# Routing slots of a mixture-of-experts layer: numbered in two sums, with the gathering and the spreading of slots put in another order

## The chip, the cores and the metric

The kernel runs on one core of a Trainium2 chip. The metric is the device time in microseconds (us) of one execution, as the median of several. Engines are named as in the profile: PE (TensorE), DVE (VectorE), ACT (ScalarE), POOL (GpSimd), SP (SyncE).

## What is computed

The reference runs two transformer layers on x, 2 x 512 tokens of 128 channels: cross attention, a mixture of experts by "expert choice", a second cross attention, and a mixture of 32 small experts by "token choice". The change is in the first mixture:

```python
scores = softmax(xf @ gate_w.T)             # 1024 tokens x 8 experts
vals, idx = top_k(scores.T, 128)            # each expert takes its 128 best tokens
y = xf[idx]                                 # gathered, layer norm
h = gelu(einsum(y, fc1s) + b1s)             # 128 -> 512
out = (einsum(h, fc2s) + b2s) * vals        # 512 -> 128
xf = xf.at[idx].add(out)                    # added back to the tokens
```

## The kernel before

Everything stays in the core's own memory, and each engine has its order of work written out by hand. Tokens stand as T = 8 tiles of 128 (tile t, partition p); there are E0 = 8 experts, and two halves b of 512 tokens. PSUM is used as 8 banks of 512 columns ("bank").

*Threshold.* For each expert a search over the bits of the scores (L672 to L705) finds the 128th largest. PE turns it to bank 6 (L1254). DVE copies it to `thr` (L708) and compares all scores with it: `gteq[:,0]` where a score is above (L710), `gteq[:,1]` where it is equal (L711).

*Slots.* PE counts with matmuls against a triangle and against ones (L1628 to L1639, 25 matmuls) how many tokens above, and above or equal, stand ahead of each token, into bank 7 and bank 6. ACT copies bank 7 to `pre` (L1101). DVE makes `slot` in four linked steps (L714 to L718): the number of a chosen token in its expert's list of 128, shifted by -200, and 0 for a token that is not chosen. A "link" is a semaphore from one DVE instruction to the next. PE then runs `idle_work(6, 5)`, six matmuls (L1260) whose result nobody reads.

*Picks and gathering.* `picks(g, t)` (L725, DVE) compares the slots of tile t with 0..127 for the four experts of group g, which gives one-hot columns. `gather(g, t0, t1)` (L1664, L1665, PE, two matmuls a tile, high and low part of the input) multiplies the tokens with them, into bank 0. ACT scales the result into `ygT` (L1112), in two pieces, the first expert's ahead. `gather_scores` (L1676) and `slot_scores` (L1685) bring the scores into the order of the slots, DVE copies them to `wslot` (L741). The picks of the second group are cut in pieces over rounds 0 to 2 (`SECOND_PICKS`).

*Spreading.* PE turns `slot` (eight transposes, L1254, by halves to banks 6 and 7), ACT copies it to `slotT` (L1106). For expert e and half b, `slots_of(e, b)` (L1695, PE) spreads row e over all partitions into bank 5, the only buffer, and DVE compares it with the partition's number (L735), which gives `pickT`, the one-hot matrix for the way back. slots_of waits until DVE has read bank 5 for the half before.

*Rounds.* Per expert: `first_layer(e)` (L1703, PE), gelu (L1133, ACT), `second_layer(e)` (L1712, L1714, PE), `high_out(e)` (L1124, ACT: the result times the score, rounded), `low_out(e)` (L746, DVE: the rest that rounding left), `scatter(e)` (L1724, L1725, PE, four matmuls over pickT into banks 6 and 7, for which low_out(e) and both halves of pickT must be there). PE's loop runs e from 0 to 9: slots_of(e,0), first_layer(e), slots_of(e,1), scatter(e-2), second_layer(e-1), a piece of the second gathering. DVE's loop runs e from 0 to 7: pickT of half 0, low_out(e-2), pickT of half 1, then a piece of the second group's picks. After the last scatter ACT copies banks 6 and 7 to xnT (L1144), PE turns it back (L1254), DVE adds it to x (L765), and the second layer's norm follows (POOL, L335). POOL waits for the second gathering before it splits the weights of the last layer (L422 to L437).

Of the kernel before, what the change touches and what calls it, by code (L numbers as in the profile page):

```python
# [13 lines left out]
P = 128  # L14
D = 128
B, S = 2, 512
T = B * S // P
# [16 lines left out]
E0, F0 = 8, 512  # L34
FT = F0 // P
CAP = B * S // E0
# [32 lines left out]
NOSLOT = 200.0  # L69
# [3 lines left out]
BF16 = mybir.dt.bfloat16  # L73
I32 = mybir.dt.int32
U8 = mybir.dt.uint8
ALU = mybir.AluOpType
# [23 lines left out]
def build(nc, x_d, ctx2_d, mask_d, watt_d, pack_d, rows_d, gate_d, fc1_d, fc2_d, wout_d, wr_d, rec_d,  # L100
          bd_d, out_d):
    with ExitStack() as ctx:
        def sb(name, shape, dt=F32):
            return ctx.enter_context(nc.sbuf_tensor(name, shape, dt))
# [19 lines left out]
        bank = ctx.enter_context(nc.psum_tensor("bank", [P, 8, 512], F32))  # L124
# [20 lines left out]
        def const(name):  # L145
            return pack[:, PACK[name][0]:PACK[name][1]]
# [45 lines left out]
        onesb = sb("onesb", [P, P], BF16)  # L192
        minusb = sb("minusb", [P, P], BF16)
        trib = sb("trib", [P, P], BF16)
# [29 lines left out]
        cand = sb("cand", [P, 1], I32)  # L224
        thr = sb("thr", [P, E0])
        gteq = sb("gteq", [P, 2, T, E0], BF16)
        pre = sb("pre", [P, T, E0])
        work = sb("work", [P, 3, T, E0])
        slot = sb("slot", [P, T, E0])
# [24 lines left out]
        pad_zero ones_ready sm_filled x1_ready x1T_psum x1T_ready logit_psum lgsub_ready lgexp_ready sc_ready screp_ready srep_psum srep_ready  # L254
        count_ready ok_ready nok_psum delta_ready prefix_ready cand_ready thr_psum gteq_ready pre_psum pre_ready slot_ready
        cleared gsum_psum gsum_ready pick_ready yh_ready yhi_ready ylo_ready res_ready gath_psum ygT_ready wrow_psum wrow_ready w_psum w_ready
# [70 lines left out]
        def _(pool):  # L327
# [14 lines left out]
            pool.memset(onesb[:, :], 1.0).then_inc(Z["consts_ready"], 1)  # L342
            pool.memset(minusb[:, :], -1.0).then_inc(Z["consts_ready"], 1)
            pool.memset(kh[:, :, :, :].bitcast(F32), 1.0).then_inc(Z["pad_zero"], 1)
            pool.memset(ks[:, :, HALF:].bitcast(F32), 0.0).then_inc(Z["pad_zero"], 1)
            pool.memset(smax[:, :, :], 0.0).then_inc(Z["pad_zero"], 1)
            pool.memset(rows[:, :], 0.0).then_inc(Z["cleared"], 1)
            pool.wait_ge(Z["consts_ready"], 4)
            rsqrt()
# [100 lines left out]
        def _(dve):  # L450
            chain = [0]

            def link(ins):

                chain[0] += 1
                ins.then_inc(Z["dve_chain"], 1)
                dve.wait_ge(Z["dve_chain"], chain[0])
# [213 lines left out]
            for k, shift in enumerate(SHIFTS):  # L671
# [35 lines left out]
            dve.wait_ge(Z["thr_psum"], 1)  # L707
            link(dve.tensor_copy(thr[:, :], bank[:, 6, 0:P].rearrange("p (e j) -> p e j", e=E0)[:, :, 0]))  # L708
            tb = thr[:, None, :].broadcast_to([P, T, E0])
            dve.tensor_tensor(gteq[:, 0], sc[:, :, :], tb, ALU.is_gt).then_inc(Z["gteq_ready"], 1)  # L710
            dve.tensor_tensor(gteq[:, 1], sc[:, :, :], tb, ALU.is_equal).then_inc(Z["gteq_ready"], 1)  # L711
            dve.wait_ge(Z["pre_psum"], 2)
            upto = bank[:, 6, 0:T * E0].rearrange("p (t e) -> p t e", t=T)
            link(dve.scalar_tensor_tensor(work[:, 0], upto, float(CAP), gteq[:, 1], ALU.is_lt, ALU.mult))  # L714
            link(dve.tensor_tensor(work[:, 1], work[:, 0], gteq[:, 0], ALU.add))
            dve.wait_ge(Z["pre_ready"], 1)
            link(dve.scalar_tensor_tensor(work[:, 2], upto, float(CAP), pre[:, :, :], ALU.min, ALU.add))
            dve.scalar_tensor_tensor(slot[:, :, :], work[:, 2], -NOSLOT, work[:, 1], ALU.add, ALU.mult)\  # L718
                .then_inc(Z["slot_ready"], 1)
            dve.wait_ge(Z["slot_ready"], 1)  # L720

            def picks(g, t):

                n = E0 // 2
                dve.tensor_tensor(pick[:, t, g * n:(g + 1) * n, :], const("iota")[:, None, :].broadcast_to([P, n, P]),  # L725
                                  slot[:, t, g * n:(g + 1) * n, None].broadcast_to([P, n, P]), ALU.is_equal)\
                    .then_inc(Z["pick_ready"], 1)

            def picks_turned(e):

                for b in range(B):
                    if b and e >= 2:
                        low_out(e - 2)
                    dve.wait_ge(Z["slotb_psum"], 2 * e + b + 1)
                    dve.tensor_scalar(pickT[:, e, b * S:(b + 1) * S], bank[:, 5, :], const("row"), None, ALU.is_equal)\  # L735
                        .then_inc(Z["pickT_ready"], 1)

# [5 lines left out]
            def low_out(e):  # L743

                dve.wait_ge(Z["ohi_ready"], e + 1)
                dve.scalar_tensor_tensor(olo[:, e, :], bank[:, second_bank(e), 0:D], wslot[:, e:e + 1], f32(ohi[:, e, :]),  # L746
                                         ALU.mult, ALU.subtract).then_inc(Z["olo_ready"], 1)

            for t in range(T):
                picks(0, t)  # L750
            for e in range(E0):
                picks_turned(e)
                if e in (1, E0 // 2):
                    slot_scores(2 * e // E0)
                for t in range(*SECOND_PICKS.get(e, (0, 0))):
                    picks(1, t)
            low_out(E0 - 2)
            low_out(E0 - 1)
# [158 lines left out]
        def _(act):  # L917
# [181 lines left out]
            act.activation(warm[:, :], neghalf[:, 0:1], ACT.Gelu_apprx_tanh).then_inc(Z["warm_done"], 1)  # L1099
            act.wait_ge(Z["pre_psum"], 1)  # L1100
            act.copy(pre[:, :, :].rearrange("p t e -> p (t e)"), bank[:, 7, 0:T * E0]).then_inc(Z["pre_ready"], 1)  # L1101
            for b in range(B):
# [149 lines left out]
        def _(pe):  # L1252
# [333 lines left out]
            logits(0)  # L1586
            pe.wait_ge(Z["consts_ready"], 6)
            for part in range(2):
# [21 lines left out]

            pe.wait_ge(Z["consts_ready"], 6)
            pe.wait_ge(Z["x1_ready"], 3)
# [13 lines left out]
            upto = bank[:, 6, 0:T * E0].rearrange("p (t e) -> p t e", t=T)  # L1626
            less = bank[:, 7, 0:T * E0].rearrange("p (t e) -> p t e", t=T)
            pe.matmul(bank[:, 7, 0:T * E0], trib[:, :], gteq[:, 0].rearrange("p t e -> p (t e)"), start=True, stop=False)  # L1628
            for t in range(T):
                ins = pe.matmul(less[:, 0:t + 1, :], minusb[:, :], gteq[:, 0, t, None, :].broadcast_to([P, t + 1, E0]),  # L1630
                                start=False, stop=(t == T - 1))
            ins.then_inc(Z["pre_psum"], 1)
            pe.matmul(bank[:, 6, 0:T * E0], trib[:, :], gteq[:, 1].rearrange("p t e -> p (t e)"), start=True, stop=False)
            for t in range(T - 1):
                n = T - 1 - t
                pe.matmul(upto[:, t + 1:, :], onesb[:, :], gteq[:, 1, t, None, :].broadcast_to([P, n, E0]),
                          start=False, stop=False)
            for t in range(T):
                ins = pe.matmul(upto, onesb[:, :], gteq[:, 0, t, None, :].broadcast_to([P, T, E0]),  # L1639
                                start=False, stop=(t == T - 1))  # L1640
            ins.then_inc(Z["pre_psum"], 1)
            idle_work(6, 5)

# [4 lines left out]
            pe.wait_ge(Z["slot_ready"], 1)  # L1648
            for b in range(B):
                for i in range(TB):  # L1650
                    ins = turn(bank[0:E0, 6 + b, i * P:(i + 1) * P], slot[:, b * TB + i, :])
                ins.then_inc(Z["slotT_psum"], 1)
            pe.wait_ge(Z["ylo_ready"], 1)
            pe.wait_ge(Z["sclo_ready"], 3)
# [73 lines left out]

            gather(0, 0, T)
            for e in range(E0 + 2):  # L1730
                if e < E0:
                    slots_of(e, 0)
                    first_layer(e)
                    slots_of(e, 1)
                if e == E0:
                    second_layer(E0 - 1)
                if e >= 2:
                    scatter(e - 2)
                if e == 0:
                    gather_scores(0)  # L1740
                if e in (1, E0 // 2):
                    slot_scores(2 * e // E0)
                if 1 <= e < E0:
                    second_layer(e - 1)
                gather(1, *SECOND_PICKS.get(e - 1, (0, 0)))
                if e == E0 // 2 - 1:
                    gather_scores(1)
# [272 lines left out]
```

## Time and profile before

| | us |
|---|---|
| median of 3 runs | 255.21 (255.02 to 256.63) |
| profiled execution, its own time | 256.02 |
| profiled execution, span | 254.2 |
| PE busy | 226.4 (89%) |
| DVE busy | 185.9 (73%) |
| ACT busy | 133.4 (52%) |
| POOL busy | 74.8 (29%) |

The time of the profiled execution is 1.8 us above its span, and 0.8 us above the median. Busy shares are means over the whole span; the stage of the change runs from about 95 to 139 us of it. A group in the trace is a source line on an engine; a duration is from an instruction's start to its end, and two instructions in a row can overlap by a little, since the next starts while the last results are written.

### The profile page before, as it was taken

To read this page: it belongs to the slowest core of one execution; us is meant where nothing else is said; L and a number is where in the kernel's file an instruction comes from. 1 tells how busy PE (TensorE), PEld (TensorE's weight loads), DVE (VectorE), ACT (ScalarE), POOL (GpSimd) and SP (SyncE) were. 2 spreads that over 40 slices of the span, in tenths; PEclk is the share of its full clock that TensorE was granted. 3 is DMA by queue.
4 is the path that set the end of the run, shared out by engine and by line. 5 is a ranking of instruction groups with operands and counts; after the bars stand their busy time and mean duration, and the time that the engine had idled before them with its cause. 6 is when DMAs were issued, how large, how long until landed. Compare 5 with 4: busy or idle time off the path is not lost.

```text
span 254.2 us, 3679 instructions
## 1 busy us (share of the span) xinstructions
PE 226.4 (89%) x1209; PEld 156.1 (61%) x1218; DVE 185.9 (73%) x452; ACT 133.4 (52%) x271; POOL 74.8 (29%) x113
## 2 busy tenths in 40 slices
PE   8889999999976649889999798886999999999993
PEld 3446544655543216667687387654888888888871
DVE  2698985954386878584443785899988888888883
ACT  2457577787428802442544447584654555455551
POOL 6244993022160400000760301200334525335000
PEclk9999999999999997999999999999999999999999
DMA  6992000000000000000150000000022131100002
GB/s 228 422 387 98 0 0 1 3 0 0 3 0 0 0 1 3 0 0 3 44 147 21 0 0 3 1 0 0 3 52 72 41 85 44 53 30 0 3 0 83
DMA packets 5144, 11.62 MB, mean 46 GB/s; under 512 B 803, under 2 KB 1923, under 8 KB 4870
## 3 DMA queue, kind: packets, MB, share of 16 engines
q1 hardware_dynamic: 4294, 10.61, 12.5%
q10 hardware_dynamic: 832, 0.78, 1.0%
q8 instruction: 10, 0.16, 0.3%
q14 instruction: 8, 0.07, 0.1%
HBM read 10.87 MB, written 0.52 MB: 45 GB/s over the span
## 4 chain that ended last, share of the span: by engine, by line
PE 69%; DVE 21%; ACT 4%; issue 3%; POOL 1%; DMA 1%; DVEq 0%; ACTq 0%; POOLq 0%
PE bank L1254 6%; PE bank L1831 5%; PE bank L1835 5%; PE bank L1832 5%; PE bank L1387 5%; PE bank L1373 4%; DVE att L673 4%; PE bank L1328 4%; PE bank L1865 3%; PE bank L1868 3%; PE bank L1866 3%; PE bank L1310 3%; PE bank L1846 3%; PE bank L1714 3%; PE bank L1703 2%
## 5 line engine op out<-in xcount | busy, mean ns | idle before, releaser
L1193 ACT ACTIVATE arena_d<-bank,bias 128x512 f32<-128x512 f32 x34 | 23.4, 688 | 31.9 <-PE bank L1835 31.9
L849 DVE SCALAR_TENSOR_TENSOR arena_d<-bank,bias,arena_d 128x512 f32<-128x512 f32 x34 | 25.5, 750 | 9.5 <-ACT arena_d L1193 9.3
L528 DVE TENSOR_REDUCE smax<-bank 128x3 f32<-128x462 f32 (+2 forms) x44 | 25.4, 620 | 5.9 <-PE bank L1328 5.6
L434 POOL CAST arena_b<-rec 128x512 fp32r<-128x512 f32 x17 | 13.4, 788 | 46.7 <-PE bank L1868 46.6
L1831 PE MATMUL bank<-arena_b 128*128 128x512 f32 x68 | 26.8, 394 | 0.1
L1835 PE MATMUL bank<-arena_b 128*128 128x512 f32 x68 | 26.5, 390 | 0.0
L1832 PE MATMUL bank<-arena_b 128*128 128x512 f32 x68 | 26.5, 390 | 0.0
L1000 ACT ACTIVATE arena_c<-bank 128x512 f32<-128x512 f32 x40 | 22.6, 597 | 7.1 <-PE bank L1373 3.3
L863 DVE TENSOR_TENSOR arena_a<-arena_d,arena_a 128x512 fp32r<-128x512 f32 x34 | 23.5, 691 | 0.8 <-ACT arena_a L1200 0.7
L1200 ACT CAST arena_a<-arena_d 128x512 fp32r<-128x512 f32 x34 | 20.8, 612 | 3.4 <-DVE arena_d L858 3.1
L858 DVE TENSOR_TENSOR arena_d<-arena_d,bank 128x512 f32<-128x512 f32 x32 | 21.8, 682 | 0.4 <-PE bank L1846 0.3
L735 DVE TENSOR_SCALAR arena_a<-bank,pack 128x512 fp32r<-128x512 f32 x16 | 12.0, 751 | 13.6 <-remote 7.2
L335 POOL TENSOR_TENSOR rstd<-vareps,neghalf 128x4 f32<-128x4 f32 x8 | 8.1, 1014 | 46.6 <-DVE vareps L476 46.6
L1328 PE MATMUL bank<-arena_a 96*128 96x462 f32 (+3 forms) x64 | 17.7, 358 | 0.4 <-DVE smax L528 0.3
L1373 PE MATMUL bank<-arena_a 100*128 100x512 f32 x40 | 17.7, 468 | 0.0
L1260 PE MATMUL bank<-pack,onesb 128*128 128x512 bf16 x65 | 16.9, 389 | 0.2
L437 POOL TENSOR_TENSOR arena_b<-rec,arena_b 128x384 fp32r<-128x384 f32 x17 | 16.3, 961 | 1.4
L1328 PEld LDWEIGHTS bank<-arena_a 96*128 96x128 f32 x64 | 11.3, 190 | 8.2 <-issue 3.4
L1868 PE MATMUL bank<-arena_a,arena_b 128*128 128x512 f32 x34 | 13.7, 403 | 1.2 <-DVE arena_a L863 1.1
L1831 PEld LDWEIGHTS bank<-arena_b 128*128 128x128 f32 x68 | 12.8, 188 | 3.2 <-issue 0.3
L1835 PEld LDWEIGHTS bank<-arena_b 128*128 128x128 f32 x68 | 12.8, 188 | 2.7
L1832 PEld LDWEIGHTS bank<-arena_b 128*128 128x128 f32 x68 | 12.8, 188 | 2.7
(254 smaller groups left out, 492.8 us busy)
## 6 DMA issues: line engine op xcount, KB each, us to landing
rec<-in_rec SPq DMA_DIRECT2D x17, 257.0 KB, 2.7
arena_d<-in_fc SPq DMA_DIRECT2D x1, 2048.0 KB, 11.0
fc<-in_fc SPq DMA_DIRECT2D x1, 2048.0 KB, 15.4
x<-in_x SPq DMA_DIRECT2D x2, 256.0 KB, 4.4
out<-x SPq DMA_DIRECT2D x2, 256.0 KB, 2.0
watt<-in_watt SPq DMA_DIRECT2D x1, 384.0 KB, 4.3
pack<-in_pack ACTq DMA_DIRECT2D x1, 382.0 KB, 5.8
ctx<-in_ctx ACTq DMA_DIRECT2D x2, 154.0 KB, 7.9
```

What stands on the lines that cost most here:

```text
L528: dve.tensor_reduce(dst, src, AX.X, ALU.max).then_inc(Z["max_done"], 1)
L849: dve.scalar_tensor_tensor(to[:, k % 2, :], bank[:, 2 + k % 2, :], bias[:, u % SPLITS, 1:2], sil[:, k % 2, :], ALU.add, ALU.mult).then_inc ...
L858: dve.tensor_tensor(hh[:, k % 2, :], gu[:, k % 2, :], bank[:, 5 - k % 2, :], ALU.mult)\
L863: dve.tensor_tensor(hlo[:, k % 2, :], hh[:, k % 2, :], f32(hhi[:, k % 2, :]), ALU.subtract)\
L1000: act.activation(pT[:, n % RING, :], bank[:, 3 + n % 2, :], ACT.Exp, scale=float(DH) ** -0.5)\
L1193: act.activation(sil[:, k % 2, :], bank[:, k % 2, :], f, bias=bias[:, STEPS[k][0] % SPLITS, 0:1])\
L1328: return pe.matmul(to, qs[0:3 * QW, cc % QSLOTS, t * P:(t + 1) * P], ks[0:3 * QW, cc, k0:k1], start=True, stop=True)
L1373: pe.matmul(bank[:, 3 + n % 2, :], ks[0:KQ, cc, j * P:(j + 1) * P], qs[0:KQ, cc % QSLOTS, :], start=True, stop=True).then_inc(Z["score_psu ...
L1831: pe.matmul(d, whi[:, r, w], y3hi[:, cs], start=True, stop=False)
L1832: pe.matmul(d, wlo[:, r, w], y3hi[:, cs], start=False, stop=False)
L1835: ins = pe.matmul(d, whi[:, r, w], y3lo[:, cs], start=False, stop=True)
L1868: pe.matmul(d, whi[:, r, w], hlo[:, k % 2, :], start=False, stop=(k == LAST[b]), skip_group_check=True)\
```

## The change

Four edits.

1. The threshold is no longer copied: the comparisons read it from bank 6. The count for "above" now counts the tokens ahead (8 matmuls, into bank 7) and can begin after the first comparison; the count for "equal" (15 matmuls, bank 6) still includes all tokens above. Each is made a slot by one DVE step (`numbered`), and a third step adds the two. ACT's copy `pre`, `thr` and `minusb` with its memset are gone, and the constants' semaphore counts one less.
2. Six filler matmuls ahead of the transposes become four.
3. PE turns the first half of the slots, gathers tile 0, turns the second half, gathers on to tile 4, spreads expert 0's first half, gathers the last three tiles, spreads its second half.
4. In the rounds, the slots of expert e+1 are spread and compared in round e: on PE slots_of(e+1,0) behind first_layer(e) and ahead of the scatter, slots_of(e+1,1) behind second_layer(e-1); on DVE pick_turned(e+1,0) first, then low_out(e-2), slot_scores and picks, then pick_turned(e+1,1).

```diff
             dve.wait_ge(Z["thr_psum"], 1)
-            link(dve.tensor_copy(thr[:, :], bank[:, 6, 0:P].rearrange("p (e j) -> p e j", e=E0)[:, :, 0]))
-            tb = thr[:, None, :].broadcast_to([P, T, E0])
+            tb = bank[:, 6, None, 0:P].rearrange("p t (e j) -> p t e j", e=E0)[:, :, :, 0].broadcast_to([P, T, E0])
             dve.tensor_tensor(gteq[:, 0], sc[:, :, :], tb, ALU.is_gt).then_inc(Z["gteq_ready"], 1)
             dve.tensor_tensor(gteq[:, 1], sc[:, :, :], tb, ALU.is_equal).then_inc(Z["gteq_ready"], 1)
-            dve.wait_ge(Z["pre_psum"], 2)
-            upto = bank[:, 6, 0:T * E0].rearrange("p (t e) -> p t e", t=T)
-            link(dve.scalar_tensor_tensor(work[:, 0], upto, float(CAP), gteq[:, 1], ALU.is_lt, ALU.mult))
-            link(dve.tensor_tensor(work[:, 1], work[:, 0], gteq[:, 0], ALU.add))
-            dve.wait_ge(Z["pre_ready"], 1)
-            link(dve.scalar_tensor_tensor(work[:, 2], upto, float(CAP), pre[:, :, :], ALU.min, ALU.add))
-            dve.scalar_tensor_tensor(slot[:, :, :], work[:, 2], -NOSLOT, work[:, 1], ALU.add, ALU.mult)\
-                .then_inc(Z["slot_ready"], 1)
+
+            def numbered(n):
+                dve.wait_ge(Z["pre_psum"], n + 1)
+                counted = bank[:, (7, 6)[n], 0:T * E0].rearrange("p (t e) -> p t e", t=T)
+                return dve.scalar_tensor_tensor(work[:, n], counted, -NOSLOT, gteq[:, n], ALU.add, ALU.mult)
+
+            numbered(0).then_inc(Z["above_ready"], 1)
+            link(numbered(1))
+            dve.wait_ge(Z["above_ready"], 1)
+            dve.tensor_tensor(slot[:, :, :], work[:, 0], work[:, 1], ALU.add).then_inc(Z["slot_ready"], 1)
...
             for t in range(T):
                 picks(0, t)
+            pick_turned(0, 0)
+            pick_turned(0, 1)
             for e in range(E0):
-                picks_turned(e)
+                if e + 1 < E0:
+                    pick_turned(e + 1, 0)
+                if e >= 2:
+                    low_out(e - 2)
                 if e in (1, E0 // 2):
                     slot_scores(2 * e // E0)
                 for t in range(*SECOND_PICKS.get(e, (0, 0))):
                     picks(1, t)
+                if e + 1 < E0:
+                    pick_turned(e + 1, 1)
...
-            act.wait_ge(Z["pre_psum"], 1)
-            act.copy(pre[:, :, :].rearrange("p t e -> p (t e)"), bank[:, 7, 0:T * E0]).then_inc(Z["pre_ready"], 1)
...
+            def ahead(n, counted):
+
+                pe.matmul(bank[:, (7, 6)[n], 0:T * E0], trib[:, :], gteq[:, n].rearrange("p t e -> p (t e)"),
+                          start=True, stop=False)
+                for t in range(T - 1):
+                    m = T - 1 - t
+                    ins = pe.matmul(counted[:, t + 1:, :], onesb[:, :], gteq[:, n, t, None, :].broadcast_to([P, m, E0]),
+                                    start=False, stop=(n == 0 and t == T - 2))
+                return ins
+
+            pe.wait_ge(Z["gteq_ready"], 1)
+            ahead(0, above).then_inc(Z["pre_psum"], 1)
             pe.wait_ge(Z["gteq_ready"], 2)
...
+            ahead(1, upto)
             for t in range(T):
                 ins = pe.matmul(upto, onesb[:, :], gteq[:, 0, t, None, :].broadcast_to([P, T, E0]),
                                 start=False, stop=(t == T - 1))
             ins.then_inc(Z["pre_psum"], 1)
-            idle_work(6, 5)
+            idle_work(4, 5)
...
-            gather(0, 0, T)
+            gather(0, 0, 1)
+            slots_turned(1)
+            gather(0, 1, 5)
+            slots_of(0, 0)
+            gather(0, 5, T)
+            slots_of(0, 1)
             for e in range(E0 + 2):
                 if e < E0:
-                    slots_of(e, 0)
                     first_layer(e)
-                    slots_of(e, 1)
+                if e + 1 < E0:
+                    slots_of(e + 1, 0)
                 if e == E0:
                     second_layer(E0 - 1)
                 if e >= 2:
...
                 if 1 <= e < E0:
                     second_layer(e - 1)
+                if e + 1 < E0:
+                    slots_of(e + 1, 1)
                 gather(1, *SECOND_PICKS.get(e - 1, (0, 0)))
```

The four transposes of a half have become a function, `slots_turned(b)`, the first call of which stands where both halves were turned before; `pick_turned(e, b)` is one half of the old `picks_turned(e)`, without the low_out inside it.

## Rows read from the trace of the kernel before

**Rows 1.** The page's busy time (share of the span) and instructions by engine.
```profile
PE 226.4 (89%) x1209; PEld 156.1 (61%) x1218; DVE 185.9 (73%) x452; ACT 133.4 (52%) x271; POOL 74.8 (29%) x113
```

**Rows 2.** Chain of waits, 94 to 105 us: start, length, engine, what, line.
```profile
94.99 0.18 DVE thr L708
...
95.61 0.20 PE bank L1628
...
96.45 1.93 PE bank L1260 x6
98.38 1.71 PE bank L1254 x8
...
104.52 1.16 PE bank L1703 x8
```

**Rows 3.** Timeline of DVE, slots and first picks: start, duration, line, operation, [idle before].
```profile
96.49 0.22 DVE L714 SCALAR_TENSOR_TENSOR work<-bank,gteq 128x64 f32<-128x64 f32 x1 [0.94 <-PE bank L1639]
...
97.53 4.91 DVE L725 TENSOR_TENSOR arena_b<-pack,slot 128x512 fp32r<-128x512 f32 x8
```

**Rows 4.** Timeline of DVE and PE, rounds 1 and 2.
```profile
108.69 0.38 PE L1695 MATMUL bank<-arena_c,osb 128*128 128x512 bf16 x1 [0.60 <-DVE arena_a L735]
...
109.11 0.75 DVE L735 TENSOR_SCALAR arena_a<-bank,pack 128x512 fp32r<-128x512 f32 x1 [0.56 <-PE bank L1695]
...
109.84 1.89 DVE L725 TENSOR_TENSOR arena_b<-pack,slot 128x512 fp32r<-128x512 f32 x3
...
111.18 1.05 PE L1703 MATMUL bank<-arena_c,arena_d 128*128 128x128 f32 x8
```

**Rows 5.** Windows: stretch, length, busy by engine (x instructions), granted PE clock, DMA.
```profile
74.00:95.00 21.00, 11.68 (x59) 4.70 (x58) 16.34 (x49) 11.03 (x26) 5.11 (x10) 1.00 0.00 0
93.00:94.00 1.00, 0.02 (x1) 0.00 (x0) 0.91 (x3) 0.00 (x0) 0.00 (x0) 1.00 0.00 0
97.00:98.00 1.00, 1.00 (x4) 0.33 (x3) 0.92 (x3) 0.00 (x0) 0.00 (x0) 0.50 0.00 0
100.00:101.00 1.00, 1.00 (x5) 0.81 (x5) 1.00 (x3) 0.57 (x1) 0.00 (x0) 0.81 0.00 0
```

**Rows 6.** Timeline of all engines, round 6 of the expert loop.
```profile
129.47 0.37 ACT L1124 ACTIVATE arena_e<-bank,wslot 128x128 fp32r<-128x128 f32 x1 [1.29 <-PE bank L1714]
129.48 1.05 PE L1703 MATMUL bank<-arena_c,arena_d 128*128 128x128 f32 x8
129.68 0.75 DVE L735 TENSOR_SCALAR arena_a<-bank,pack 128x512 fp32r<-128x512 f32 x1 [1.48 <-remote]
...
130.35 0.34 DVE L746 SCALAR_TENSOR_TENSOR arena_e<-bank,wslot,arena_e 128x128 fp32r<-128x128 f32 x1
...
130.58 0.38 PE L1695 MATMUL bank<-arena_c,osb 128*128 128x512 bf16 x1
...
130.75 0.19 PEld L1724 LDWEIGHTS bank<-arena_a,arena_e 128*128 128x128 f32 x1
...
131.08 0.40 PE L1725 MATMUL bank<-arena_a,arena_e 128*128 128x512 f32 x1
...
133.02 1.05 PE L1703 MATMUL bank<-arena_c,arena_d 128*128 128x128 f32 x8
```

**Rows 7.** Timeline of PE, rounds 2 to 4: first layer (L1703), second matmul of the scatter (L1725).
```profile
113.04 0.39 PE L1725 MATMUL bank<-arena_a,arena_e 128*128 128x512 f32 x1
...
116.37 1.05 PE L1703 MATMUL bank<-arena_c,arena_d 128*128 128x128 f32 x8
...
118.06 0.39 PE L1725 MATMUL bank<-arena_a,arena_e 128*128 128x512 f32 x1
...
122.06 1.05 PE L1703 MATMUL bank<-arena_c,arena_d 128*128 128x128 f32 x8 [0.16 <-issue]
...
123.91 0.39 PE L1725 MATMUL bank<-arena_a,arena_e 128*128 128x512 f32 x1
```

**Rows 8.** Timeline of POOL behind the stage.
```profile
142.88 1.01 POOL L335 TENSOR_TENSOR rstd<-vareps,neghalf 128x4 f32<-128x4 f32 x1 [11.31 <-DVE vareps L476]
```

More of the change, by code:

```diff
@@ L192, in build @@
         onesb = sb("onesb", [P, P], BF16)
-        minusb = sb("minusb", [P, P], BF16)
         trib = sb("trib", [P, P], BF16)
@@ L224, in build @@
         cand = sb("cand", [P, 1], I32)
-        thr = sb("thr", [P, E0])
         gteq = sb("gteq", [P, 2, T, E0], BF16)
-        pre = sb("pre", [P, T, E0])
         work = sb("work", [P, 3, T, E0])
@@ L254, in build @@
         pad_zero ones_ready sm_filled x1_ready x1T_psum x1T_ready logit_psum lgsub_ready lgexp_ready sc_ready screp_ready srep_psum srep_ready
-        count_ready ok_ready nok_psum delta_ready prefix_ready cand_ready thr_psum gteq_ready pre_psum pre_ready slot_ready
+        count_ready ok_ready nok_psum delta_ready prefix_ready cand_ready thr_psum gteq_ready pre_psum above_ready slot_ready
         cleared gsum_psum gsum_ready pick_ready yh_ready yhi_ready ylo_ready res_ready gath_psum ygT_ready wrow_psum wrow_ready w_psum w_ready
@@ L342, in _ @@
             pool.memset(onesb[:, :], 1.0).then_inc(Z["consts_ready"], 1)
-            pool.memset(minusb[:, :], -1.0).then_inc(Z["consts_ready"], 1)
             pool.memset(kh[:, :, :, :].bitcast(F32), 1.0).then_inc(Z["pad_zero"], 1)
@@ L347, in _ @@
             pool.memset(rows[:, :], 0.0).then_inc(Z["cleared"], 1)
-            pool.wait_ge(Z["consts_ready"], 4)
+            pool.wait_ge(Z["consts_ready"], 3)
             rsqrt()
@@ L727, in picks, with pick_turned @@
                     .then_inc(Z["pick_ready"], 1)
[L729 to L736, printed above, removed]
+            def pick_turned(e, b):
+                dve.wait_ge(Z["slotb_psum"], 2 * e + b + 1)
+                dve.tensor_scalar(pickT[:, e, b * S:(b + 1) * S], bank[:, 5, :], const("row"), None, ALU.is_equal)\
+                    .then_inc(Z["pickT_ready"], 1)
             def slot_scores(g):
@@ L1586, in _ @@
             logits(0)
-            pe.wait_ge(Z["consts_ready"], 6)
+            pe.wait_ge(Z["consts_ready"], 5)
             for part in range(2):
@@ L1609, in _ @@
             ins.then_inc(Z["cw_psum"], 1)
-            pe.wait_ge(Z["consts_ready"], 6)
+            pe.wait_ge(Z["consts_ready"], 5)
             pe.wait_ge(Z["x1_ready"], 3)
@@ L1623, in _ @@
             turn(bank[:, 6, 0:P], prefix[:, :].bitcast(F32).broadcast_to([P, P])).then_inc(Z["thr_psum"], 1)
-            pe.wait_ge(Z["gteq_ready"], 2)
[L1626 to L1637, printed above, removed]
+            above = bank[:, 7, 0:T * E0].rearrange("p (t e) -> p t e", t=T)
+            upto = bank[:, 6, 0:T * E0].rearrange("p (t e) -> p t e", t=T)
+            def ahead(n, counted):
[8 more added lines that the diff above has]
+            ahead(0, above).then_inc(Z["pre_psum"], 1)
+            pe.wait_ge(Z["gteq_ready"], 2)
+            ahead(1, upto)
             for t in range(T):
@@ L1648, in _, with slots_turned @@
             pe.wait_ge(Z["slot_ready"], 1)
-            for b in range(B):
+            def slots_turned(b):
                 for i in range(TB):
@@ L1652, in _ @@
                 ins.then_inc(Z["slotT_psum"], 1)
+            slots_turned(0)
             pe.wait_ge(Z["ylo_ready"], 1)
```

## The prediction, made before the changed kernel was run

> **What bounds the kernel now.** I read the page first: TensorE (PE) is busy 226.4 us, 89% of the span of 254.2 us [rows 1]. Busy is not bound, so I then read the chain of waits over the stretch that the change touches, about 95 to 139 us. It has three parts.
>
> From 94.99 us the chain is a relay of short steps. VectorE (DVE) copies the threshold, compares, PE counts, and then PE runs six filler matmuls (L1260, "idle_work") and eight slot transposes [rows 2]. The filler is on the chain because it is queued ahead of the transposes: DVE had the slots done at 97.50 (four links from 96.49, picks start at 97.53 [rows 3]), and the transposes began only at 98.38 in the chain. PE then works without a gap until the first gathering's end; ScalarE (ACT) scales it, and the first layer starts at 104.52 [rows 2].
>
> From 104.52 to 111.2 us DVE is the limit. Its picks (L725, some 0.63 us one after another) and its pickT compares (L735, 0.75) alternate, and PE waits for the one buffer, bank 5 (108.69 waits for L735) [rows 4].
>
> From first_layer(2) at 111.18 PE is the limit. A round of the expert loop takes 133.02 - 129.48 = 3.54 us there [rows 6]. The scatter's second matmul starts at 131.08, its first therefore streams from 130.85, and from there to 133.02 I find PE without a gap. From 129.48 to 130.85, 1.37 us, it streams the first layer (0.95: its 1.05 less the last one's drain) and a spread (0.22), so a round stands still for only some 0.2 us and would take 3.33 without that. The reason is the order of PE's queue: slots_of(e,0), then first_layer(e), then slots_of(e,1), then scatter(e-2). While PE streams the first layer, DVE turns the first spread into pickT (L735, 129.68 to 130.43) and then does low_out(e-2) (L746, 130.35 to 130.69), for which the scatter waits. PE's weight load for the scatter follows at 130.75, 0.06 after it [rows 6]. So first_layer is the cover for pickT plus low_out.
>
> **The change, part by part.** All against the profiled execution (256.02 us, span 254.2). For the working I write F(e) for the start of first_layer(e), S(e) for the moment at which scatter(e)'s first matmul streams, taken as the start of its second matmul less 0.23 us.
>
> *Threshold to slots.* The copy of thr goes: 0.20 us less, from 94.99 to the comparison's 95.19 [rows 2] (the comparison then reads the same 64 values from PSUM; L714 reads PSUM and takes 0.22 us, like its neighbours, so I add 0; between 0 and 0.06). PE starts counting after the first comparison, 0.15 us sooner, and one matmul fewer; I take 0.17 (bounds 0 to 0.25). After the counting two links are left of four, 97.53 - 96.49 = 1.04 halves: -0.52 [rows 3]. Slots at 97.53 - 0.89 = 96.64. ACT's copy of pre was off the chain: 0. The memset that goes is at the start on GpSimd (POOL), no one's bound: 0.
>
> *Filler and first gathering.* Filler starts at 96.45 - 0.37 = 96.08 in the chain's terms, four of them at full clock end about 96.9, when the slots are just there. So transposes start some 1.35 us sooner. But the granted clock is 0.50 from 97 on and comes back to full within 100 to 101 (0.81 of it on the mean) [rows 5]; work of that stretch moves at half pace, so 1.35 us sooner there is worth 0.7 us at its end. slots_of(0,0), now inside the gathering, costs 0.22. The picks (0.61 each, from 96.64) are all done by 101.6 and hold nobody. First gathering ends 0.5 earlier; F(0) = 104.52 - 0.55 = 103.97. Bounds: with no slow stretch a further 1.2 us saved (DVE is then the limit soon); with one twice as long 1.7 lost.
>
> *DVE-bound part.* F(0) 103.97; slots_of(1,0) behind it on PE at +0.96 = 104.93; a spread takes 0.42 us to DVE's start (108.69 to 109.11 [rows 4]): 105.35. Then on DVE in order pickT(1,0) 0.67, two picks 1.25, pickT(1,1) to its end 0.75: 108.02; PE's slots_of(2,0) 0.15 later, 108.17. DVE again at 108.59: pickT(2,0) 0.67, wslot 0.07, three picks 1.88, pickT(2,1) 0.75: 111.96; slots_of(3,0) at 112.1. F(2) lies within, at about 110.6, 0.6 ahead of 111.18. This is the lead that the front of the change wins.
>
> *The rounds.* Here the new order is first_layer(e), slots_of(e+1,0), scatter(e-2). DVE's order is pick_turned(e+1,0), then low_out(e-2). So scatter(e-2) waits for low_out(e-2), which is queued on DVE behind a compare whose input PE makes immediately ahead of the scatter, with no work between the two on PE. Queued behind the scatter on PE are the second layer, the next spread, the gathering and the next first layer, all in order; the whole stage waits. From the start of the spread: 0.42 to DVE, 0.67 for pickT, 0.34 for low_out, 0.06 to PE's load, 0.11 until it streams [rows 6] = 1.60 us, of which 0.22 is the spread itself. That is 1.38 us of stillness in each of rounds 2 to 6 (round 7 has no pick_turned(8,0)). Before, this same latency was covered by first_layer and a spread.
>
> Here a rule of the skill bears on it, beside the row: L746 began at 130.35, when L735 let it, though its input from ACT was there at 129.84 [rows 6], so DVE kept its order. The Trainium skill (page "TensorE: Matmul & The Clock Gate", section "Architectural detail: the array is 16× 32×32, not 1× 128×128") says that ACT and DVE are strictly first in, first out, and that PE may only pull weight loads ahead of matmuls still running. By that rule the full wait stands and my sum is +5.7; if instead low_out could pass a waiting compare, the wait would go and the sum would be -0.5. The trace agrees with the rule.
>
> Worked through, with the part from one scatter to the next first layer as before:
> - S(0): DVE at 112.1 + 0.42 = 112.5, + 0.67 + 0.34 + 0.17 = 113.7, against 113.04 - 0.23 = 112.81 before [rows 7]: +0.9.
> - F(3): 116.37 - 112.81 = 3.56 later, 117.2. S(1) = F(3) + 0.95 + 1.60 = 119.8, before 118.06 - 0.23 = 117.83: +2.0.
> - F(4) came 122.06 - 117.83 = 4.23 after S(1). It waits for ygT, which hangs on the end of the second gathering. The spread that lay inside this wait now lies ahead of the gathering and pushes it back by its 0.22: 4.45, so F(4) = 124.2. S(2) = 124.2 + 2.55 = 126.8, before 123.91 - 0.23 = 123.68 [rows 7]: +3.1.
> - Round 5: F(5) came at 129.48 - 3.54 = 125.94, 2.26 behind S(2), so now 129.0. In rounds 5 and 6 the spread is held back a little more, since pickT(e,1) comes from a spread issued just before F(e): -0.22 + 0.42 + 0.75 + 0.15 = 1.10 instead of 0.95. S(3) = 129.0 + 1.10 + 1.60 = 131.7, before 1.37 after F(5) as in round 6 (131.08 - 0.23 - 129.48 [rows 6]), 127.3: +4.4.
> - Round 6: once more 2.70 against 1.37: +5.7.
> - Round 7: no compare ahead of low_out(5); 0. Tail (scatters 6 and 7): unchanged, 0.
>
> Bounds of the sum: each stall 1.1 (if the 0.06, 0.11 and part of the drain vanish) to 1.5 us, five of them, so -1.4 to +0.6; the clock's -1.2 to +1.7 from above.
>
> *After the stage.* The chain goes on through POOL's reciprocal root at 142.88, where POOL had been idle for 11.31 us [rows 8]. Its splits of the last layer's weights begin after the second gathering, at most 3 us later than now, and fit into that idle time. So everything behind moves whole: +5.7. 256.02 + 5.7 = 261.7 for the profiled execution; the median of the runs shown is 0.81 below the profiled one, so 255.21 + 5.7 = 260.9.
>
> **The rivals.**
> *A, other side: faster.* The waits at bank 5 were the only cost, and taking them out of the way of PE brings rounds 2 to 7 to the streams' 3.33: front -0.55, and -0.2 in each of six rounds, -1.8 in all, 253.4. For it: spreads are now issued a whole first layer ahead of their use. Against it: the scatter also waits for low_out, and the order of DVE's queue puts that last. It decides by one number, the wait ahead of L1724: under some 0.3 us a round the kernel is faster; above it slower.
> *B, no slow clock stretch in the front.* PE goes back to work some 0.4 us sooner, so the clock may stay. For it: less idling than before; against it: the fall follows the stillness around 93 to 95.6 (0.02 us busy between 93 and 94 [rows 5]), which the change shortens little. +5.7 - 1.2 = +4.5, 259.7.
> *C, the clock falls in the rounds.* PE then stands still 1.38 of each 4.8 us. Each slow stretch like that of 97 to 100.4 costs 1.7 us; two of them 264.3. Against it: from 74 to 95 us PE was busy 11.68 of 21 us in bursts, with a granted clock of 1.00 throughout [rows 5], and the rounds will be denser than that. The Trainium skill (same page, section "A second HAM failure mode: psum-queue depth-cycling") tells of a kernel whose short idles between groups of matmuls made the clock swing between its two levels; that would speak for C, and the trace so far does not agree.
> *D, the wait is half hidden*, because something ahead of the scatter that I took as bound turns out to give way: +2.5 to +3.5, about 258.2.
>
> **How the numbers follow.** Forecast (full stall, front as counted) 0.72; A 0.03; B 0.10; C 0.05; D 0.07; 0.03 for a gain and a stall that cancel, within 1%. The measurement can tell about 1%, 2.6 us, from no change: faster takes A; same takes the last; slower the rest less a little of D: 0.03, 0.04, 0.93. Range: the forecast's own bounds, 260.9 - 1.4 - 1.2 = 258.3 with both at their low ends and 260.9 + 0.6 + 1.7 = 263.2 with both at their high ends. Both ends at once are unlikely; 258.6 to 262.7 holds the forecast, B and the upper part of D, and leaves C and A out.
>
> **What would show it.** Right: L1724 preceded by a PE wait of 1.2 to 1.4 us, released by L746, in five rounds, and none such in round 7; F(e) to F(e+1) 4.8 us in place of 3.54; first gathering ended 0.3 to 0.8 us sooner with the granted clock still 0.50 around 98; slots done near 96.6 (after an unchanged 94.97). ACT's first L1144 copy at about 144.8 against 139.11. Wrong: rounds of 3.3 to 3.6 us (A), a granted clock of 1.00 around 98 (B), or of 0.5 anywhere from 112 to 145 (C), or stalls well under 1 us (D).

## The result, and the profile of the changed kernel

The changed kernel takes 261.88 us in the median of four runs (261.38 to 262.44); the kernel before took 255.48 in the median of its four beside them. The ratio is 1.024, 95% interval 1.020 to 1.029. So it is 6.4 us slower; forecast were +5.7 and 260.9, with a range of 258.6 to 262.7. The profiled execution took 262.44 us, 6.42 more than the one before. The ratios below leave out the two executions that took over 1.5% longer than the fastest of their kernel, 263.14 us of kernel 7, which is the one with its trace, and 265.24 us of kernel 8.

The page's busy time moves little from [rows 1]: PE has 2.7 us more in a span that is 6.4 us longer. What grew is time in which PE stood still, and, as it turned out, the time at a low clock:

```profile
span 260.6 us, 3669 instructions
...
PE 229.1 (88%) x1206; PEld 157.2 (60%) x1215; DVE 185.3 (71%) x450; ACT 133.4 (51%) x270; POOL 74.7 (29%) x112
```

Round 6 answers to [rows 6]. These are lines of the timeline of all engines (L1708 is first_layer, L1700 the spread, L728 the pickT compare, L739 low_out, L1729 and L1730 the scatter; PEld is a weight load on PE, and the spread's own matmul record is missing here, so its load stands for it):

```profile
134.65 1.05 PE L1708 MATMUL bank<-arena_c,arena_d 128*128 128x128 f32 x8
...
135.72 0.10 PEld L1700 LDWEIGHTS bank<-arena_c,osb 128*128 128x128 bf16 x1 [0.21 <-issue]
...
136.16 0.75 DVE L728 TENSOR_SCALAR arena_a<-bank,pack 128x512 fp32r<-128x512 f32 x1 [0.56 <-PE bank L1700]
136.83 0.34 DVE L739 SCALAR_TENSOR_TENSOR arena_e<-bank,wslot,arena_e 128x128 fp32r<-128x128 f32 x1
137.22 0.19 PEld L1729 LDWEIGHTS bank<-arena_a,arena_e 128*128 128x128 f32 x1 [1.41 <-DVE arena_e L739]
...
137.56 0.39 PE L1730 MATMUL bank<-arena_a,arena_e 128*128 128x512 f32 x1
...
139.49 1.05 PE L1708 MATMUL bank<-arena_c,arena_d 128*128 128x128 f32 x8
...
140.76 0.50 PE L1729 MATMUL bank<-arena_a,arena_e 128*128 128x512 f32 x1 [0.21 <-DVE arena_e L739]
```

The round takes 139.49 - 134.65 = 4.84 us, where 3.54 stood before. The load for the scatter found its engine idle for 1.41 us, and the bracket names low_out as what ended that. Low_out itself ran as soon as the compare ahead of it let go, and the compare started 0.44 us after the load of a spread that PE made last before the scatter. In round 7, which has no such compare, PE waits 0.21 us (the last line).

Summed over the stage, the view of the scatter's own line gives the same. This is the changed kernel; each idle stretch is counted for PE and again for its loads, so the sum is about twice the wait (in rounds 2 to 6 the loads alone sat idle for 1.41, 1.49, 1.49, 1.41 and 1.41 us):

```profile
L1729 PE MATMUL bank<-arena_a,arena_e x16: 392/436/504, 114.5 to 145.4; 128*128 128x512 f32 x16
its engine sat idle before it (us, times) until:
  DVE arena_e L739: 14.9, 13
```

The same view of the kernel before, for its line L1724:

```profile
  DVE arena_e L746: 1.2, 4
```

The start S(e) of each scatter's first matmul, taken as in the prediction from its second, can be set against the kernel before. F(e) is again the start of first_layer(e):

| | F(2) | S(0) | S(1) | S(2) | S(3) | S(4) | S(5) | ACT's copy behind the stage |
|---|---|---|---|---|---|---|---|---|
| before | 111.18 | 112.81 | 117.83 | 123.68 | 127.32 | 130.85 | 134.39 | 139.11 |
| changed | 111.67 | 114.64 | 120.68 | 127.54 | 132.49 | 137.33 | 140.86 | 145.59 |
| later by | 0.49 | 1.83 | 2.85 | 3.86 | 5.17 | 6.48 | 6.47 | 6.48 |

From F(2) to S(4) the five rounds add 5.99 us. That is the whole loss but 0.49, and the 0.49 is in the front (all work of the stage ahead of F(2)), where I had expected a lead of 0.6. The chain of waits there (start, length, engine, what, line; L1258 is the filler, L1252 the transposes) shows how:

```profile
95.31 0.23 PE bank L1628
...
96.47 1.71 PE bank L1258 x4
98.18 0.85 PE bank L1252 x4
...
104.53 0.47 ACT arena_c L1110
```

Counting began at 95.31, 0.3 sooner than before, but the filler comes no sooner than in [rows 2] (96.45), and four of them take 1.71 us. The windows say why (last columns: granted clock, DMA share, GB/s):

```profile
81.00:84.00 3.00, 3.00 (x10) 0.97 (x11) 2.35 (x7) 3.00 (x6) 2.08 (x1) 0.50 0.00 0
...
94.30:101.10 6.80, 6.26 (x41) 3.86 (x42) 5.25 (x13) 0.90 (x2) 0.00 (x0) 0.50 0.01 2
```

In this execution the lower of the two levels, 1.2 GHz, held from 94.3 to 101.1 us, twice as long as before. There was another such stretch around 81 to 84 us in the threshold search, which cost nothing that shows: the last step of the search began at 92.36, against 92.47 before. The last turn of the thresholds, the counting, the filler, all eight transposes and the gathering's first tile with part of the second ran at half pace. Slots were done at 97.0 (97.5 before, 96.6 expected), and the first layer began at 105.04 against 104.52. In the rounds themselves the clock did not fall:

```profile
104.00:145.00 41.00, 32.61 (x220) 25.23 (x222) 18.36 (x33) 14.95 (x46) 8.93 (x17) 1.00 0.13 33
```

### The profile page after: what moved, and what is told of

Read it like the earlier page. It is cut to its first block, busy times and chain, and to the rows that moved or that the text cites. A ratio compares the mean times of both kernels' runs of the same rounds, so it can differ in the third digit from the quotient of the medians.

```text
span 260.6 us, 3669 instructions
## 1 busy us (share of the span) xinstructions
PE 229.1 (88%) x1206; PEld 157.2 (60%) x1215; DVE 185.3 (71%) x450; ACT 133.4 (51%) x270; POOL 74.7 (29%) x112
## 4 chain that ended last, share of the span: by engine, by line
PE 69%; DVE 21%; ACT 4%; issue 3%; another core or an unknown queue 1%; POOL 1%; DVEq 0%; ACTq 0%; POOLq 0%
PE bank L1252 5%; PE bank L1843 5%; PE bank L1847 5%; PE bank L1844 5%; PE bank L1385 5%; PE bank L1371 4%; PE bank L1326 4%; DVE att L669 3%; DVE arena_a L728 3%; PE bank L1877 3%; PE bank L1880 3%; PE bank L1278 3%; PE bank L1878 3%; PE bank L1308 3%; PE bank L1858 3%; PE bank L1719 3%
## 5 line engine op out<-in xcount | busy, mean ns | idle before, releaser
L728 DVE TENSOR_SCALAR arena_a<-bank,pack 128x512 fp32r<-128x512 f32 x16 | 12.0, 749 | 19.0 <-PE bank L1700 14.7
L1258 PE MATMUL bank<-pack,onesb 128*128 128x512 bf16 x63 | 18.1, 422 | 0.2
```

## Experiments

Theory Q is the prediction's: scatter(e-2) waits for low_out(e-2), queued on DVE behind a compare whose input PE makes just ahead of that scatter. Its rivals were R, that PE's new order costs the time whatever DVE does, and C, that the clock does. Comparisons are with the kernel before on the same chip, which read 256.6, 256.5 and 257.3 us in the three sets.

**1. Low_out first.**

```diff
             for e in range(E0):
-                if e + 1 < E0:
-                    pick_turned(e + 1, 0)
                 if e >= 2:
                     low_out(e - 2)
+                if e + 1 < E0:
+                    pick_turned(e + 1, 0)
```

> The changed kernel with one swap on DVE: in each round low_out(e-2) stands ahead of pick_turned(e+1,0), nothing else moved. Theory Q (the wait ahead of the scatter is low_out queued behind a compare whose spread PE makes just ahead of the scatter): the five waits of 1.3 to 1.4 us go, low_out is done during first_layer, rounds 5 and 6 shrink from 4.8 to 3.5 us, total about 5.9 less than the changed kernel, 255.5 to 256.5. Theory R (it is PE's own order that costs: the spreads ahead of the scatter, whatever DVE does): unchanged, 261 to 262. Theory C (the granted clock is most of it): 260 to 261.

Measured: 255.9 us, ratio 0.998 (0.995 to 1.000). The swap of two DVE instructions gives the loss back. Round 6 in its timeline:

```profile
128.69 1.05 PE L1708 MATMUL bank<-arena_c,arena_d 128*128 128x128 f32 x8
...
129.56 0.34 DVE L739 SCALAR_TENSOR_TENSOR arena_e<-bank,wslot,arena_e 128x128 fp32r<-128x128 f32 x1
129.76 0.10 PEld L1700 LDWEIGHTS bank<-arena_c,osb 128*128 128x128 bf16 x1 [0.21 <-issue]
...
129.96 0.50 PE L1729 MATMUL bank<-arena_a,arena_e 128*128 128x512 f32 x1 [0.21 <-DVE arena_e L739]
130.21 0.75 DVE L728 TENSOR_SCALAR arena_a<-bank,pack 128x512 fp32r<-128x512 f32 x1 [0.30 <-PE bank L1700]
...
132.22 1.05 PE L1708 MATMUL bank<-arena_c,arena_d 128*128 128x128 f32 x8
```

Low_out now lies beside first_layer and the compare beside the scatter; the round is 3.53 us. PE's order is that of the changed kernel, so R falls. C had asked for 260 to 261 us here and falls too.

**2. The front alone, and 3. the rounds alone.** Kernel 2 has the new sums, four fillers and the early first gathering, with spreads and rounds as before. Kernel 3 is the kernel before with the new rounds. The diff of kernel 2 is against the changed kernel and that of kernel 3 against the kernel before; in both the loops of the rounds are left out:

```diff
 kernel 2
             gather(0, 0, 1)
             slots_turned(1)
-            gather(0, 1, 5)
-            slots_of(0, 0)
-            gather(0, 5, T)
-            slots_of(0, 1)
+            gather(0, 1, T)
 kernel 3
             gather(0, 0, T)
+            slots_of(0, 0)
+            slots_of(0, 1)
```

> Edits 1 to 3 without edit 4: slots in two sums, four fillers, first gathering begun with the first pick; the spreads (also those of expert 0) and DVE's rounds as in the kernel before. Theory Q: all of the loss is in edit 4, so this is 0.3 to 1.0 below the kernel before, 254.5 to 255.2, unless the slow stretch of the clock around 94 to 101 us takes it back (then equal, 255.5). A theory in which the front itself costs, by the earlier slow stretch: 256.0 to 256.5.

> The kernel before with edit 4 alone: spreads of expert 0 behind the whole first gathering, rounds in the new order on PE and DVE. Theory Q: +6.0 (1.34 + 1.03 + 1.0 + 1.31 + 1.32 read off the two traces), 261.3 to 261.9, so e2 and e3 add up to the whole change. If the loss needed the front and the rounds together: 257 to 259.

Measured: kernel 2 256.95 us, ratio 0.999 (0.997 to 1.002), so the gain of 0.3 to 1.0 us did not come; kernel 3 264.0 us, ratio 1.027 (1.023 to 1.031). The loss is all in the rounds: from F(2) to S(4) kernel 3 needs 5.97 us more than the kernel before. In all it lost about 1 us more than I expected. In its trace 0.8 us of that is ahead of the first layer (10.36 us from the start of the threshold's copy, 9.53 before), because without the spread inside the gathering its first layer waits for a compare too:

```profile
104.05 0.75 DVE L731 TENSOR_SCALAR arena_a<-bank,pack 128x512 fp32r<-128x512 f32 x1 [1.80 <-remote]
104.95 0.38 PE L1698 MATMUL bank<-arena_c,osb 128*128 128x512 bf16 x1 [1.17 <-DVE arena_a L731]
105.16 1.05 PE L1706 MATMUL bank<-arena_c,arena_d 128*128 128x128 f32 x8
```

That kernel 2 gains nothing measurable was at first odd, since in its trace ACT's copy behind the stage starts at 137.21, 1.9 us sooner than before. Its windows say where the lead went:

```profile
96.00:99.00 3.00, 2.91 (x18) 1.79 (x17) 2.93 (x7) 1.14 (x2) 0.00 (x0) 1.00 0.02 5
99.00:102.00 3.00, 3.00 (x12) 1.58 (x11) 2.33 (x4) 0.01 (x1) 0.00 (x0) 1.00 0.00 0
144.00:147.00 3.00, 2.34 (x9) 2.32 (x10) 1.11 (x4) 0.59 (x1) 0.21 (x1) 0.62 0.00 0
147.00:150.00 3.00, 3.00 (x23) 3.00 (x22) 2.37 (x4) 1.65 (x6) 0.00 (x0) 0.81 0.00 0
```

The slow stretch is not at 97 to 100 us here but at 145 to 149, in the chain of the second attention. With it most of the lead is gone: the span is 253.9 against 254.2. That is one execution. Over all twelve of kernel 2 the mean granted clock was 0.975 in seven, lower than in any of the 23 of the kernel before beside them (0.980 to 0.995), so low stretches came more often in it; where in those seven, no trace shows.

**4. More filler in the threshold search.**

```diff
                 if k + 1 < len(SHIFTS):
-                    idle_work(5, 5)
+                    idle_work(8, 5)
```

> The changed kernel with eight filler matmuls in place of five in each of the first seven steps of the threshold search, so PE stands still for 0.2 us a step in place of 1.0. If the slow clock around 94 to 101 us follows from that stillness: granted clock 1.00 in windows from 94 to 101, the front shorter by 1.2 to 2.5 us, 259.4 to 260.7. If the clock falls for another reason, or because of the still stretch after the last step alone: no change, 261.9, or more where the added fillers run at half clock and delay the search.

Measured: 261.7 us, ratio 1.017 (1.014 to 1.021), so the total missed what was expected (259.4 to 260.7), though the front did as expected. It ran at 1.00 throughout and its first layer began at 102.73, 2.3 us sooner than in the changed kernel's trace. But a slow stretch came at 151 to 155 us, where the changed kernel's trace had none. The one of its six executions with a mean granted clock of 1.000 took 260.22 us.

**5. and 6. Filler at each of those places.** Kernel 5 is kernel 1, kernel 6 the kernel before, both with this:

```diff
-                    idle_work(5, 5)
+                    idle_work(8, 5)
...
-            idle_work(12, 5)
+            idle_work(17, 5)
...
             inputs_turned(0)
+            idle_work(2, 5)
             cross_scores(0)
...
-            idle_work(3, 1)
+            idle_work(5, 1)
...
-            idle_work(3, 0)
+            idle_work(5, 0)
```

> The changed kernel with low_out first (as e1) and more filler wherever PE stood still ahead of a slow stretch in the runs so far: 8 in place of 5 in the threshold search, 17 in place of 12 behind the stage, 2 between the first transposes of the second attention and its scores, 5 in place of 3 twice. If stillness of PE brings the slow stretches on: no window below 1.00 from 74 to 160 us, one stretch of 1.2 to 1.8 us saved against e1, 254.0 to 254.8. If the clock falls whatever PE does there, only later: 255.5 to 256.5 as e1. If the fillers delay work behind them: above 256.5.

> The kernel before with the same fillers and nothing else. If the slow stretch cost it 1.2 to 1.8 us in each execution: 254.8 to 255.4 where the kernel before reads 256.6 in such a comparison. If not: 256.6 or more.

Measured: kernel 5 takes 254.46 us, ratio 0.991 (0.987 to 0.994), and is faster than both kernels of this study. Kernel 6 takes 255.5, ratio 0.995 (0.994 to 0.997), 0.1 above the range expected. Kernel 5's windows over nearly its whole span:

```profile
0.00:75.00 75.00, 71.91 (x381) 39.65 (x382) 50.97 (x139) 44.15 (x83) 32.90 (x47) 1.00 0.26 97
75.00:110.00 35.00, 28.46 (x176) 15.46 (x179) 28.11 (x71) 16.10 (x38) 4.48 (x7) 1.00 0.00 1
110.00:150.00 40.00, 38.22 (x246) 29.21 (x248) 21.97 (x59) 17.07 (x50) 11.24 (x20) 1.00 0.13 35
150.00:249.00 99.00, 93.53 (x438) 73.93 (x439) 83.42 (x183) 55.82 (x100) 26.24 (x39) 1.00 0.09 25
```

Kernel 6's trace still had one slow stretch, at 163 to 167 us, behind the last place I had filled. So fillers do not rule a fall out where they are not. What they did shows best over all executions. The mean granted clock was 0.979 to 0.995 in the kernel before (all three sets) and 0.987 to 0.998 in kernel 6, 0.974 to 0.993 in kernel 1 and 0.998 to 1.000 in kernel 5.

**7. Cure on PE's side.** DVE as in the changed kernel, the spread ahead of the first layer:

```diff
+                if e + 1 < E0:
+                    slots_of(e + 1, 0)
                 if e < E0:
                     first_layer(e)
-                if e + 1 < E0:
-                    slots_of(e + 1, 0)
```

> The changed kernel, DVE untouched, with slots_of(e+1,0) ahead of first_layer(e) on PE, so that a first layer (0.95 us) lies between the spread and the scatter again. Theory Q by its own numbers: the wait ahead of L1729 falls from 1.38 to about 0.4 us, but where no gathering lies between the two spreads (rounds 5 and 6) PE now waits 0.9 us for the one buffer instead, so only rounds 2 to 4 gain, together 1.3 to 2.0 us: 260.0 to 260.8 where the changed kernel reads 262 to 262.5. If the place of the spread alone were the fault, all of it would come back: 256 to 257.

Measured: 261.1 us, ratio 1.015 (1.011 to 1.020), with runs from 258.4 to 263.1. That is 0.3 above the range expected, and beside the changed kernel's 1.017 (below) it decides nothing, so the trace has to. Its round 6:

```profile
131.64 0.75 DVE L728 TENSOR_SCALAR arena_a<-bank,pack 128x512 fp32r<-128x512 f32 x1 [2.53 <-remote]
132.54 0.38 PE L1700 MATMUL bank<-arena_c,osb 128*128 128x512 bf16 x1 [1.15 <-DVE arena_a L728]
132.75 1.05 PE L1708 MATMUL bank<-arena_c,arena_d 128*128 128x128 f32 x8
...
134.01 0.50 PE L1729 MATMUL bank<-arena_a,arena_e 128*128 128x512 f32 x1 [0.21 <-DVE arena_e L739]
```

The wait ahead of the scatter has all but gone and stands ahead of the spread instead, 1.15 us, for the one buffer. Its first scatter starts at 113.00, which by the measure used here makes S(0) 113.11, and the granted clock is 1.00 from 104 to 145 us. From S(0) to ACT's copy behind the stage it needs 142.38 - 113.11 = 29.27 us, the changed one 145.59 - 114.64 = 30.95, 1.7 less, all of it between S(0) and S(2); from S(2) on the two are alike. Round 2's own gain lies ahead of S(0), though. Counted from F(0) (104.41 and 105.04) the stage is 37.97 against 40.55 us, 2.6 less, more than the 1.3 to 2.0 expected for rounds 2 to 4. So the order on PE gives back part of the loss, the order on DVE all of it.

**8. A third order, 9. the changed kernel with the fillers, 10. the changed kernel again.** Kernel 8 has the fillers and this:

```diff
 DVE
                 if e + 1 < E0:
                     pick_turned(e + 1, 0)
-                if e >= 2:
-                    low_out(e - 2)
...
+                if 1 <= e < E0 - 1:
+                    low_out(e - 1)
                 if e + 1 < E0:
                     pick_turned(e + 1, 1)
 PE
                 if e < E0:
                     first_layer(e)
-                if e + 1 < E0:
-                    slots_of(e + 1, 0)
                 if e == E0:
                     second_layer(E0 - 1)
                 if e >= 2:
                     scatter(e - 2)
+                if e + 1 < E0:
+                    slots_of(e + 1, 0)
 ACT
-                if e >= 2:
+                if e >= 2 and e != 4:
                     high_out(e - 2)
...
                 if e == 3:
+                    high_out(2)
                     gathered(1)
```

> The fillers of e5 and a third order of the rounds: on PE first_layer(e), scatter(e-2), slots_of(e+1,0), second_layer(e-1), slots_of(e+1,1); on DVE low_out(e-1) one compare earlier than in any order so far, ahead of pick_turned(e+1,1); on ACT high_out(2) ahead of the second gathering's scaling. Theory Q, used to build: each of the four steps has PE work of its own length beside it, so a round stands still for less than 0.1 us and takes 3.4 us (3.54 in e5), and scatter(2) no longer waits for ACT (0.8 us): 252.8 to 253.8, 0.7 to 1.5 below e5. If rounds are bound by PE's streams alone already: 254.4 as e5.

> The changed kernel, its order untouched, with the fillers of e5. Theory Q: against e5 (254.46 in its own comparison) it differs only in the order of low_out and pick_turned(e+1,0), with the clock at full in both, so +5.9: 260.0 to 260.7, a ratio to the kernel before of 1.014 to 1.016. If the slow clock in the front made up part of the five waits: 257 to 259.

> The changed kernel as it is, on the chip of these runs, to see how far its time goes with the slow stretches of the clock: between 260.5 (one or none) and 263.5 (three), against e9 0.8 to 2.0 more in the median.

Measured, with the kernel before at 257.3 us beside them: kernel 8 252.5 us, ratio 0.983 (0.980 to 0.985), 0.3 below the range expected; kernel 9 260.2, ratio 1.012 (1.010 to 1.015); kernel 10 261.4, ratio 1.017 (1.014 to 1.019), 1.2 above kernel 9. Kernels 9 and 5 differ in the order of two DVE instructions alone, and in both traces the granted clock is 1.00 from 0 to 249 us: 260.21 - 254.46 = 5.75 us for five waits, 1.15 each. The two medians come from two sets of runs; within the two traces the rounds from F(2) to S(4) differ by 6.09. Kernel 8's round 6 in its timeline (L1709 first layer, L1730 scatter, L1701 spread, L1720 second layer):

```profile
126.61 1.05 PE L1709 MATMUL bank<-arena_c,arena_d 128*128 128x128 f32 x8
126.90 0.35 DVE L739 SCALAR_TENSOR_TENSOR arena_e<-bank,wslot,arena_e 128x128 fp32r<-128x128 f32 x1 [0.65 <-ACT arena_e L1122]
127.17 0.74 DVE L728 TENSOR_SCALAR arena_a<-bank,pack 128x512 fp32r<-128x512 f32 x1
...
127.42 0.48 PE L1730 MATMUL bank<-arena_a,arena_e 128*128 128x512 f32 x1
...
128.43 0.39 PE L1701 MATMUL bank<-arena_c,osb 128*128 128x512 bf16 x1
...
128.71 1.11 PE L1720 MATMUL bank<-fc,arena_c 128*128 128x128 f32 x8
...
129.97 1.05 PE L1709 MATMUL bank<-arena_c,arena_d 128*128 128x128 f32 x8
```

The round takes 3.36 us, against 3.33 of PE's streams in the prediction's count. Low_out(e-2) is done at 127.25, 0.17 us before the scatter starts. One compare lies beside the first layer and the scatter, the other (128.86) beside the second layer. Kernel 8 changes the order on three engines at once; how much each bought was not tested.

Kernel 10 is the changed kernel once more, and its trace is a second look at the prediction. It has one slow stretch in the search and a single one in the front:

```profile
81.00:84.00 3.00, 2.71 (x9) 0.86 (x10) 2.40 (x11) 3.00 (x7) 1.73 (x1) 0.59 0.00 0
...
96.00:99.00 3.00, 3.00 (x24) 1.68 (x21) 2.43 (x7) 0.00 (x0) 0.00 (x0) 0.56 0.02 5
```

| | F(0) | F(2) | S(0) | S(1) | S(2) | S(3) | ACT's copy behind the stage |
|---|---|---|---|---|---|---|---|
| forecast | 103.97 | 110.6 | 113.7 | 119.8 | 126.8 | 131.7 | 144.8 |
| kernel 10 | 103.92 | 110.55 | 113.52 | 119.56 | 126.41 | 131.36 | 144.47 |

Its execution took 261.40 us, 5.4 more than the profiled one of the kernel before; forecast were 5.7.

## Why the prediction was right, and which of its terms were not

*The mechanism* was right, step by step. The wait ahead of the scatter was forecast at 1.38 us in rounds 2 to 6 and none extra in round 7; the loads' idle time reads 1.41 to 1.49 in those five rounds, and S(5) is no later against before than S(4). Kernel 1 takes the cause away and the time comes back; kernels 5 and 9 price it at a full clock.

*The sum of the rounds* was forecast as 5.7 + 0.6 = 6.3 and measured 5.99. By rounds: 1.34 (forecast 1.5), 1.02 (1.1), 1.01 (1.1), 1.31 (1.3), 1.31 (1.3). The first wait has the forecast's length: the spread ahead of scatter(0) waits for a compare that ends at 112.91, and S(0) follows 1.73 us later (forecast from 111.96 to 113.7). Only F(2), put at "about 110.6", lies 0.1 later against that compare than I had it. In the third I let the new place of the spread push F(4) back by its 0.22; F(4) came 4.28 us behind S(1), against 4.23 before, so it pushed by 0.05.

*The front* is the term that was wrong for the profiled execution. "First gathering ends 0.5 earlier; F(0) = 103.97" came out as 105.04. What failed was to carry the slow stretch of [rows 5] over as it was, from 97 to 100.4, as if it belonged to the program. Its place and number change from execution to execution: the same program in kernel 10's trace had a single one, and its F(0) was 103.92. So the forecast of F(0) holds for one execution and not for another, and that the profiled one fell within the range is owed to the bounds given for this, -1.2 and +1.7.

The front's own work can be compared from the start of the threshold's copy, or of the first comparison where there is no copy, to F(0). With one slow stretch in it the kernel before takes 9.53 us and kernel 1 9.00, 0.5 less, as forecast. With none the kernel before (kernel 6) takes 8.78 and kernels 2, 4, 5, 8 and 9 take 7.9, 0.9 less. With the double one the changed kernel takes 10.01.

*The rivals.* A (faster) fell with the 1.41 us of idle time. B (no slow stretch in the front) is real as a state of the front, in kernels 2 and 4, but in both a slow stretch came later, and 259.7 was not seen as a time of the changed kernel (its lowest of nine was 261.06). C asked for a fall in the rounds; the windows read 1.00 from 104 to 145 us in the changed kernel. D (half hidden) is out, with 1.41 us or more in each of the five rounds.

*The total* came out 0.7 higher in difference than forecast: rounds 0.3 less, front 1.1 more, 0.1 less behind the stage. In kernel 10's execution it came out 0.3 lower, which is the rounds alone.

## What to carry to other kernels

When work is moved on an engine that others feed, follow each relay from one engine to the next and back, and look at what the first engine does meanwhile. Here first_layer was the cover for a compare and a rounding step, and moving the spread behind it uncovered both, five times. Of two instructions on one queue, the one that another engine is about to wait for goes ahead of one whose input is still being made; swapping two was worth some 5.8 us here. And a small lead measured at one place can be undone by a slow stretch of the clock elsewhere, so look at the granted clock over the whole span before calling an edit worthless.

## What the runs showed of the hardware that I had not expected

The granted clock of PE fell for a few us at a time in places that differ from execution to execution of nearly the same program: at 97 to 100 us in the kernel before, at 81 to 84 and 94.3 to 101.1 in the changed one, at 81 to 84.5 and 95.4 to 98.7 in the same program traced again (kernel 10), at 145 to 149 in kernel 2, at 151 to 155 in kernel 4, at 163 to 167 in kernel 6. In the two that I looked at closely, PE had been standing still in part shortly before: 0.02 us busy between 93 and 94 in the kernel before [rows 5], and 1.63 of 3 us in kernel 2 ahead of its fall:

```profile
141.00:144.00 3.00, 1.63 (x7) 0.65 (x5) 2.49 (x13) 0.88 (x2) 2.02 (x3) 1.00 0.00 0
```

Such stillness does not settle it. In the 4 us from 91 to 95 PE was busy for 1.78 us in the kernel before and in kernels 1, 2 and 3 alike; a fall followed within 3 us in three of them, and in kernel 2 none did for 50 us. In the front one such stretch is worth 0.8 us (the kernel before against kernel 6) to 1.1 (kernel 1 against kernel 2), a double one 2.1 to 2.3. The Trainium skill (page "TensorE: Matmul & The Clock Gate", section "What's actually happening") says that the gate follows PE's activity but does not start its count with the kernel, so that the place of a change of clock varies from run to run. The traces agree in that the same program had its second stretch at 94.3 to 101.1 us in one execution and at 95.4 to 98.7 in another. Fillers at the still places bought 1.0 us (kernel 6 against the kernel before) with no change to the work. That stillness has a part in it is supported by kernels 5, 8 and 9, whose windows show no slow stretch from 75 to 150 us, and by the mean granted clocks of all executions, 0.988 to 1.000 in kernel 9 against 0.976 to 0.993 in the nine of the changed kernel. How much of it suffices stays open: the rounds of the changed kernel stood still for 1.4 us of every 4.8 and the clock did not fall in them in either trace.
